# A two-layer graph network on one core: two PSUM banks for the hop rows, hops spread over eight half steps

**Profile.** The page is one execution under the profiler, slowest core; times in us unless marked ns, Lnnn a source line. Parts: engine busy times, 40 slices in busy tenths (PEclk is TensorE's granted clock), DMA queues, the critical chain, the costliest instruction groups (busy, mean ns, idle before and its releaser), DMA issues.

```text
span 3800.9 us, 83881 instructions
## 1 busy us (share of the span) xinstructions
PE 2516.7 (66%) x31810; PEld 2221.3 (58%) x31810; DVE 2207.4 (58%) x4538; ACT 1562.1 (41%) x2925; POOL 2174.5 (57%) x2188
## 2 busy tenths in 40 slices
PE   2357666666666666766763667777776776777776
PEld 2246656565555565656652556666666666666665
DVE  6456667666666666666542245555555555555554
ACT  0023333333333333333421235555555555555554
POOL 5565555555555545555572766555566656655665
PEclk6557777777777777777775689999999999999999
DMA  3223333333333333333432346555655655665553
GB/s 93 80 80 96 86 93 90 87 95 87 87 96 89 86 97 84 93 89 87 108 81 86 69 118 143 134 126 123 139 131 130 140 130 129 133 137 135 132 134 84
DMA packets 714677, 402.68 MB, mean 106 GB/s; under 512 B 573425, under 2 KB 678589, under 8 KB 714030
## 3 DMA queue, kind: packets, MB, share of 16 engines
q1 hardware_dynamic: 644648, 319.56, 33.4%
q0 software_dynamic: 69632, 77.73, 10.8%
HBM read 263.09 MB, written 133.99 MB: 104 GB/s over the span
## 4 chain that ended last, share of the span: by engine, by line
PE 33%; DVE 23%; issue 14%; ACT 13%; POOL 10%; DMA 5%; SPq 1%; DVEq 1%; ACTq 0%; POOLq 0%
PE psum L1434 10%; POOL rows L639 8%; DVE pick L1108 8%; PE psum L1479 5%; ACT away L720 5%; ACT stage L741 4%; PE psum L1522 4%; PE psum L1697 3%; DMA rows<-msg_table,src_idx 3%; PE psum L1461 3%; DVE onehot L948 3%; DVE in_list L1067 3%; PE psum L1526 2%; DVE slot_pick L1095 2%; PE psum L1562 2%
## 5 line engine op out<-in xcount | busy, mean ns | idle before, releaser
L639 POOL DMA_INDIRECT rows<-in_x,src_idx x896 | 909.2, 1015 | 355.3 <-issue 270.6
L639 POOL DMA_INDIRECT rows<-msg_table,src_idx x896 | 889.8, 993 | 334.2 <-issue 272.7
L1479 PE MATMUL psum<-table,slot_pick 125*128 125x192 bf16 x2400 | 454.4, 277 | 722.1 <-ACT stage L741 692.4
L741 ACT CAST stage<-psum 128x384 bf16<-128x384 f32 x1200 | 568.8, 474 | 819.8 <-PE psum L1479 812.2
L1095 DVE TENSOR_SCALAR slot_pick<-psum,part_col 125x512 bf16<-125x512 f32 x600 | 449.3, 749 | 417.9 <-PE psum L1461 416.5
L1479 PEld LDWEIGHTS psum<-table,slot_pick 125*128 125x128 bf16 x2400 | 169.0, 103 | 842.8 <-ACT stage L741 402.0
L720 ACT ACTIVATE away<-psum,part 128x512 f32<-128x512 f32 x384 | 264.0, 687 | 885.8 <-DVE pick L1108 885.8
L1522 PE MATMUL psum<-slots,pick 100*128 100x64 bf16 x9216 | 520.6, 203 | 12.8 <-ACT pick L724 9.5
L1108 DVE TENSOR_TENSOR pick<-psum,part_col 100x1024 bf16<-100x1024 f32 x384 | 468.4, 1220 | 93.2 <-PE psum L1500 92.6
L654 POOL DMA_INDIRECT list_rows<-x_parts,list_idx x192 | 191.9, 1000 | 548.4 <-PE psum L1526 516.7
L1522 PEld LDWEIGHTS psum<-slots,pick 100*128 100x128 bf16 x9216 | 453.6, 105 | 25.8 <-issue 18.0
(11 more groups left out here) (145 smaller groups left out, 3594.0 us busy)
## 6 DMA issues: line engine op xcount, KB each, us to landing
slot_rows<-stage SPq DMA_DIRECT2D x600, 192.0 KB
slots<-slot_rows SPq DMA_DIRECT2D x192, 600.0 KB
shared<-in_edge_attr SPq DMA_DIRECT2D x207, 256.0 KB
rows<-in_x,src_idx POOLq DMA_INDIRECT x896
rows<-msg_table,src_idx POOLq DMA_INDIRECT x896
x_parts<-table SPq DMA_DIRECT2D x1, 4687.5 KB
table<-msg_parts SPq DMA_DIRECT2D x1, 4687.5 KB
msg_parts<-shared SPq DMA_DIRECT2D x47, 96.0 KB
```

What stands on the lines that cost most here:

```text
L639: pool.indirect_dma_start(out=rows[:, h, k * d:(k + 1) * d], out_offset=None, in_=from_table, in_offset=bass.IndirectOffsetOnAxis(ap=src_i ...
L741: nc.scalar.copy(stage[:, b, part * hop_f:(part + 1) * hop_f], hop_ps).then_inc(s.staged, 1)
L1479: last = nc.tensor.matmul(hop_ps[:, i * d3:(i + 1) * d3], slot_pick[:, chunk % SLOTS, c * SLOT:(c + 1) * SLOT], table[:, chunk % hops * HO ...
```

**Old kernel.**

| what | value |
|---|---|
| median of 3 runs | 3789.17 us (3781.8 to 3798.72) |
| profiled execution | 3802.66 us, span 3800.9 us |
| busy TensorE (PE) | 2516.7 us, 66% |
| busy VectorE (DVE) | 2207.4 us, 58% |
| busy GpSimd (POOL) | 2174.5 us, 57% |
| busy ScalarE (ACT) | 1562.1 us, 41% |
| granted TensorE clock, mean | 0.817 |
| chain that ended last, by engine | PE 33%, DVE 23%, issue 14%, ACT 13%, POOL 10%, DMA 5% |

**Task.**

```python
def reference(x, src, dst, edge_attr, W1, b1, W2, b2, W_msg, b_msg, W_upd, b_upd, eps):
    # x 12500x64, 212500 edges sorted by dst, edge_attr 212500x64, all float32
    agg = segment_sum(x[src], dst)                                   # layer 0
    x = layernorm(x + relu((x + agg) @ W1 + b1) @ W2 + b2)
    msg = gelu(concat([x[src], edge_attr]) @ W_msg + b_msg)          # layer 1
    agg = segment_sum(msg, dst)
    return layernorm(x + gelu(((1 + eps) * x + agg) @ W_upd + b_upd))
```

**Modification.** Hop rows alternate between two banks (3 and 5 in layer 0, 3 and 6 in layer 1), so a hop waits for the copy of the last hop but one. To free them, layer 0's picked rows have one bank instead of two, and layer 1's transposed edge features share bank 4 with the message product. A slab's 50 hops are spread as 7, 6, 7, 6, 7, 6, 7, 4 over eight half steps instead of 8, 8, 8, 8, 8, 8, 2, 0; a slab's last four hops take the first five turns, and the next slab's first load is issued in that half step. Codes are spread, and one-hot matrices made, one place sooner in the order of TensorE, VectorE and ScalarE.

```diff
     def hops_of(j):
...
-        at = (k + 1) * slab_hops + TURNS * i
-        return list(range(at, min(at + TURNS, (k + 2) * slab_hops)))
+        n = [7, 6, 7, 6, 7, 6, 7, 4]
+        at = (k + 1) * slab_hops + sum(n[:i])
+        return list(range(at, at + n[i]))
+
+    def slab_ends(j):
+        all_of = hops_of(j)
+        return len(all_of) > 0 and all_of[-1] % slab_hops == slab_hops - 1

     def hops_at(j, turn):
         all_of = hops_of(j)
-        return all_of[len(all_of) * turn // TURNS:len(all_of) * (turn + 1) // TURNS]
+        turns_of = TURNS - 3 if slab_ends(j) else TURNS
+        return all_of[len(all_of) * turn // turns_of:len(all_of) * (turn + 1) // turns_of]
...
-        hop_ps = bank(3)[:, 0:hop_f]
-        pick_ps = [bank(4), bank(5)]
+        hop_ps = [[bank(3)[:, 0:hop_f], bank(5)[:, 0:hop_f]], [bank(3)[:, 0:hop_f], bank(6)[:, 0:hop_f]]]
+        pick_ps = bank(4)
         msg_ps, picked_ps = bank(4), bank(5)
...
-        eat_ps = bank(6)
+        eat_ps = bank(4)
...
             def half_step(n, j, store):
                 m = j - lead
-                if 0 <= m < n_e - 1:
+                if 0 <= m < n_e - 1 and not slab_ends(j):
                     load_slots(n, m + 1)
                 for at in hops_of(j):
                     if at % HOPS == HOPS - 1:
                         store_hop(n, at // HOPS)
-                if m == -1:
-                    load_slots(n, 0)
+                if slab_ends(j):
+                    load_slots(n, m + 1)
...
             def hop(n, at):
-                if at >= 1:
-                    pe.wait_ge(s.staged, at)
+                if at >= 2:
+                    pe.wait_ge(s.staged, at - 1)
...
             def pick_rows(n, hh, part, out_ps, fresh):
-                    if n == 0 and m >= SLOTS:
-                        pe.wait_ge(copied, m - SLOTS + 1)
+                    if n == 0 and m >= 1:
+                        pe.wait_ge(copied, m)
...
             def ea_turn(g):
+                if g >= SLOTS:
+                    pe.wait_ge(pre_ready, p_in_front(g))
...
             def edge_product(g):
                 else:
                     to, alone_in_bank = msg_ps, True
+                    pe.wait_ge(eat_ready, 2 * (g // 2) + 2)
...
             def half_step0(j):          # TensorE, layer 0
                 do_hops(0, j, 0)
                 if j >= 1:
                     sum_rows(g - 1)
+                if m >= 0:
+                    spread_codes(0, 2 * m + 1)
                 do_hops(0, j, 1)
...
                 if m >= 0:
-                    pick_rows(0, 2 * m, 1, to, False)
-                    spread_codes(0, 2 * m + 1)
+                    pick_rows(0, 2 * m, 1, pick_ps, False)
                 do_hops(0, j, 3)
...
                 sum_rows(g)
+                if 0 <= m + 1 < n_e:
+                    spread_codes(0, 2 * m + 2)
                 do_hops(0, j, 4)
...
                 do_hops(0, j, 5)
-                if 0 <= m + 1 < n_e:
-                    spread_codes(0, 2 * m + 2)
                 if m >= 0:
-                    pick_rows(0, 2 * m + 1, 0, to, False)
+                    pick_rows(0, 2 * m + 1, 0, pick_ps, False)
...
             def half_step0(j):          # ScalarE, layer 0
                 for k in (0, 1):
                     stage_hops(0, j, k)
+                if m >= 0:
+                    list_onehot(0, 2 * m + 1)
...
-                stage_hops(0, j, 2)
-                if m >= 0:
-                    list_onehot(0, 2 * m + 1)
...
```

More of the change, by code:

```diff
@@ L109, in p_of, with p_in_front @@
         return g if g < PRELUDE else PRELUDE + (g - PRELUDE) // 2
+    def p_in_front(g):
+        first = 2 * (g // 2)
+        return first if first <= PRELUDE else PRELUDE + (first - PRELUDE) // 2
     def p_at(c):
@@ L740, in stage_hops @@
                             act.wait_ge(L[0].stored[b], 16 * stores_of(b, n_slabs * hops))
-                    nc.scalar.copy(stage[:, b, part * hop_f:(part + 1) * hop_f], hop_ps).then_inc(s.staged, 1)
+                    nc.scalar.copy(stage[:, b, part * hop_f:(part + 1) * hop_f], hop_ps[n][at % 2]).then_inc(s.staged, 1)
             def copy_picked(m):
@@ L747, in copy_picked @@
                     act.wait_ge(s.summed, group_of_e(m - SLOTS) + 1)
-                nc.scalar.copy(picked[:, e, :], pick_ps[e]).then_inc(copied, 1)
+                nc.scalar.copy(picked[:, e, :], pick_ps).then_inc(copied, 1)
             def hidden(s, func, bias, j, n):
@@ L777, in half_step0 @@
                     stage_hops(0, j, k)
+                if m >= 0:
+                    list_onehot(0, 2 * m + 1)
                 if turn and j % 2 == 0:
                     hidden0(N[0], turn[0], turn[2])
+                for k in (2, 3):
+                    stage_hops(0, j, k)
                 if turn and j % 2 == 1:
                     keep_x1(N[0], turn[0], turn[2])
-                stage_hops(0, j, 2)
-                if m >= 0:
-                    list_onehot(0, 2 * m + 1)
-                for k in (3, 4, 5):
-                    stage_hops(0, j, k)
+                stage_hops(0, j, 4)
                 if 0 <= m + 1 < n_e:
                     list_onehot(0, 2 * m + 2)
-                stage_hops(0, j, 6)
+                for k in (5, 6):
+                    stage_hops(0, j, k)
                 if m >= 0:
@@ L828, in half_step1 @@
                     stage_hops(1, j, k)
+                if m >= 0:
+                    list_onehot(1, 2 * m + 1)
                 if turn and j % 2 == 0:
                     hidden1(N[1], turn[0], turn[2])
[L831 to L834, removed]
+                for k in (2, 3):
                     stage_hops(1, j, k)
@@ L837, in half_step1 @@
                     eat_copy(g + 2)
-                stage_hops(1, j, 5)
+                stage_hops(1, j, 4)
+                if 0 <= m + 1 < n_e:
+                    list_onehot(1, 2 * m + 2)
+                for k in (5, 6):
+                    stage_hops(1, j, k)
                 if g + 3 < n_groups:
                     eat_copy(g + 3)
-                stage_hops(1, j, 6)
-                if 0 <= m + 1 < n_e:
-                    list_onehot(1, 2 * m + 2)
+                gelu(g + 1)
                 stage_hops(1, j, 7)
-                gelu(g + 1)
                 if turn and j % 2 == 0:
@@ L1202, in half_step0 @@
                     add_group(0, g - 1)
+                if m >= 0:
+                    rank_onehots(0, 2 * m + 1)
+                slot_onehots(0, j, 1)
                 make_onehot(0, g + 1)
-                if turn and j % 2 == 1:
-                    scale0(N[0], turn[0], turn[2])
-                slot_onehots(0, j, 1)
                 for c in (2 * j, 2 * j + 1):
@@ L1211, in half_step0 @@
                     list_flag()
+                if turn and j % 2 == 1:
+                    scale0(N[0], turn[0], turn[2])
+                slot_onehots(0, j, 2)
                 if first:
@@ L1217, in half_step0 @@
                     find_over(un)
-                slot_onehots(0, j, 2)
-                if m >= 0:
-                    rank_onehots(0, 2 * m + 1)
                 slot_onehots(0, j, 3)
                 add_group(0, g)
-                if g + 2 < n_groups:
-                    make_onehot(0, g + 2)
+                if 0 <= m + 1 < n_e:
+                    rank_onehots(0, 2 * m + 2)
                 slot_onehots(0, j, 4)
@@ L1232, in half_step0 @@
                     merge_flags()
+                slot_onehots(0, j, 5)
+                if g + 2 < n_groups:
+                    make_onehot(0, g + 2)
                 if turn and j % 2 == 0:
                     center(N[0], turn[0], turn[2])
-                slot_onehots(0, j, 5)
-                if 0 <= m + 1 < n_e:
-                    rank_onehots(0, 2 * m + 2)
                 for k in (6, 7):
@@ L1286, in half_step1 @@
                 slot_onehots(1, j, 0)
+                if j >= 1:
+                    add_group(1, g - 1)
+                if m >= 0:
+                    rank_onehots(1, 2 * m + 1)
+                slot_onehots(1, j, 1)
                 if turn and j % 2 == 1:
                     scale1(N[1], turn[0], turn[2])
-                if j >= 1:
-                    add_group(1, g - 1)
                 make_onehot(1, g + 1)
-                slot_onehots(1, j, 1)
                 if m < 0:
                     before_add(g + 1)
[L1295 to L1298, removed]
+                for k in (2, 3, 4):
+                    slot_onehots(1, j, k)
                 add_group(1, g)
+                if 0 <= m + 1 < n_e:
+                    rank_onehots(1, 2 * m + 2)
                 if g + 2 < n_groups:
                     make_onehot(1, g + 2)
-                for k in (4, 5):
-                    slot_onehots(1, j, k)
+                slot_onehots(1, j, 5)
                 if turn and j % 2 == 0:
                     center(N[1], turn[0], turn[2])
[L1306 to L1309, removed]
+                for k in (6, 7):
+                    slot_onehots(1, j, k)
```

(51 more changed lines are left out.)

**Predicted.** No engine's work but the ring between the engines' fixed orders was taken to bound the kernel. A third of TensorE's 692 us wait, 230 us, was taken as saved: 3789 - 230 = about 3560 us, between 3390 and 3740.

**Outcome.** Run time went down by 14.7%.

The changed kernel takes 3234.95 us (median of 4 runs, 3229.34 to 3240.34), beside 3793.94 us for the kernel before (the median with a fourth run added to the three of the table above): a ratio of 0.853 (95% interval 0.8503 to 0.8558), 559 us less. The forecast was 3560 us, between 3390 and 3740: the direction held, the size did not.

A forecast was written before the change was run, and what follows sets the result against it.

The forecast's parts named there:

- the ring of waits: Both layers: the engines' fixed orders wait for each other and set the pace; TensorE busy 539 of 800 and 1072 of 1550 us.
- The chain of one-hot matrix, distances, copy and next hop: VectorE's one-hot matrix (1.24 us), ScalarE's distances (0.70) and list's matrix, copy of a hop (0.47), then TensorE's next hop (0.32).
- a third of the 692 us is really saved: Of TensorE's 692 us idle for the copy of hop rows, 230 us would come off the kernel's time.
- TensorE's 692 us before hops: TensorE's idle time before hops for the copy of hop rows, of 722 us before hops; most should leave TensorE.
- GpSimd's gathers as the floor: GpSimd is the next floor: 1.30 us x 1088 gathers, about 1410 us of layer 1's 1720.
- the price of 0.99 us for a gather: Time of one gather on GpSimd, with 0.30 us between gathers, used for layer 1's floor.
- the banks as the first gain: The second bank gives every hop a whole turn of slack, so most of TensorE's 692 us wait should leave.
- the sooner codes as a help to them: Codes spread sooner put the one-hot chain ahead of its use, helping most of the 692 us leave TensorE; no own size.
- half steps with two hops or none already ran at GpSimd's pace: Hops spread evenly let these half steps carry more work at no cost there: the second gain, given no size.
- the end of a slab: Strongest way to slower: last hops just ahead of first load stall TensorE 10 us or more in 24 slabs; about 3850 us.
- the sharing of banks: Layer 0's single pick bank and layer 1's edge transposes should cost little; no size given.

**Why the prediction had the direction and missed the size.**

**The main cause.** Before, TensorE's picks (the matmuls that take rows out of the slot and list buffers) came too late for GpSimd: GpSimd waited 844.3 us until a list buffer had been picked from, and no engine was full. The change took 806.7 us off that wait, and GpSimd, which with its pauses was already the fullest engine of both layers, now waits for hardly anyone. It gave back 219.0 us because its gathers became longer, most of it held behind VectorE's one-hot matrices (the last section has the trace). The difference, 588 us, is the gain (573 us between the two spans). Two parts of the change carry most of it, the order in layer 0 alone and the bank in both layers: putting back the old order of codes and one-hot matrices alone brought 228 us back, all in layer 0 (3462.5 us); making a hop wait for the copy of the hop before again brought 237 us back, half in each layer (3471.9 us). Putting back the uneven hops brought 103 us back (3337.8 us).

**Right: no engine bounded the kernel, the ring of waits did.** The chain of one-hot matrix, distances, copy and next hop was there in layer 0, and in the changed kernel the distances and the copy have each shrunk to 1% of the chain that ended last, from 5% and 4%.

**Right in kind, wrong in size: "a third of the 692 us is really saved".** This is the step that failed: 230 us were put down as saved, and 559 us were. That most of TensorE's 692 us before hops would leave was right (177 are left). The third was a guess on the wrong row. TensorE's wait before hops shows where the ring stopped, not what it cost: with the hop's old wait put back, TensorE still stood 609.3 us for copies, nearly the 692.4 of before, and the kernel was 329 us faster than the kernel before (3471.9 us against 3800.8 beside it). The wait that bounds the loss is the one of the engine that becomes the limit, GpSimd's 844.3 us for TensorE's picks. That row is a ceiling, and not yet a forecast: the trace of before could not tell how much of the wait would go (with the banks alone 532.5 us of it stayed), nor that the gathers would take 219 us more.

**Half right: GpSimd's gathers as the floor.** The floor was worked out for layer 1 only (about 1410 us of 1720), which leaves some 310 us in that layer and says nothing of layer 0. But layer 0 was the further from it: GpSimd was taken for 570 of 800 us there, pauses between gathers included, and for 79% in layer 1. Layer 0 gave 391 us (1728 to 1337, over 95 half steps), layer 1 gave 162 (1535 to 1373). And the price of 0.99 us for a gather did not hold in the changed kernel: the row gathers take 1.12 on the mean, which raises a half step's ten gathers from 10 x 1.30 = 13.0 to 10 x 1.42 = 14.2 us. Layer 0 now runs at 1337 / 95 = 14.1 us for a half step and layer 1 at 14.5.

**Wrong in weight: the banks as the first gain, the sooner codes as a help to them.** The banks alone make 3463.9 us, 60% of the gain, but the order alone makes 3585.4, and in layer 0 it does more than the banks (1489 against 1563 us over 95 half steps). With both banks and the old order, ScalarE's stall for VectorE only moved: TensorE waited 223.3 us for the copy of layer 0's picked rows, which sits behind the same stall, and 27.6 with the new order.

**Right in layer 1: "half steps with two hops or none already ran at GpSimd's pace", so the even spread is a gain.** From one pair of list gathers to the next, the half steps with few hops or none took 13.0 us (median) in layer 1 of the kernel before, which is that pace, and the full ones 17.4. In layer 0 they took 16.5 us, so there the sentence did not hold. The even spread alone makes 3631.9 us, a ratio of 0.957, and 129 us of it are in layer 1 (1535 to 1406), 46 in layer 0.

**Right: the end of a slab is harmless.** The fear was a stall of TensorE for the slab's first load. The picks of the changed kernel wait 0.9 us in all for slot rows. By its waits the sharing of banks is cheap too, though no run had it alone: TensorE's picks of layer 0 show no wait for the copy of the one pick bank, and the edge products wait 64.9 us for ScalarE's copy of the transposed edges, as a new wait in layer 1, where GpSimd sets the end.

**What to carry to other kernels.**

When engines of equal load wait for each other in a ring, find the one that will be the limit once the ring is loose, and take what that engine waits for as the ceiling of the gain; another engine's large wait may stay while the time falls. A second buffer frees one consumer of a stalled engine, and the next consumer behind the same stall takes the wait over: move the stalled engine's work too, so that it never stands in front of what others need. Work out the floor for each stage, not for one, and allow for the limiting engine's instructions becoming longer when another engine's order changes. An order that helps one stage may cost the next: this one gained 238 us in layer 0 and cost 14 in layer 1.

**What the runs showed of the hardware that was not expected.**

**Gathers became longer with the order of VectorE's work, not with the load on the DMA engines.** The median gather is 944 to 947 ns in every kernel. The means of the two layers' row gathers are 1015 and 993 ns before, 1014 and 989 with the banks alone, 1120 and 1121 with the change, and 1159 and 1151 with the new order alone, where layer 1 is no faster than before and the DMA engines moved 131 GB/s in it (133 in the kernel before). With the banks alone they moved 150 GB/s in layer 1, and its gathers stayed at 989 ns. Nor is it how busy GpSimd or VectorE is: with the new order alone GpSimd still waited 347 us for picks, and VectorE was busy for 53% of layer 1 (55% before). A long one in the changed kernel, GpSimd's timeline and then VectorE's (start us, us):

```profile
912.01 0.97 POOL L651 DMA_INDIRECT rows<-in_x,src_idx  x1 [0.30 <-issue]
913.28 2.46 POOL L651 DMA_INDIRECT rows<-in_x,src_idx  x1 [0.30 <-issue]
916.04 1.32 POOL L651 DMA_INDIRECT rows<-in_x,src_idx  x1 [0.30 <-issue]
```

```profile
912.83 1.23 DVE L1121 TENSOR_TENSOR pick<-psum,part_col 100x1024 bf16<-100x1024 f32 x1
913.97 0.95 DVE L961 TENSOR_TENSOR onehot<-iota_w,dst_loc 128x768 f32<-128x768 f32 x1
914.84 0.75 DVE L1108 TENSOR_SCALAR slot_pick<-psum,part_col 125x512 bf16<-125x512 f32 x1
915.50 0.57 DVE L1040 TENSOR_REDUCE ranks<-psum 128x4 f32<-128x400 f32 x1
```

The gather that began at 913.28 lasted until 915.74, which is 0.82 us after the end (914.92) of a one-hot matrix made of two operands in SBUF. The trace has many like it: of the changed kernel's 366 gathers longer than 1.2 us, 283 end between 0.81 and 0.83 us after such a matrix, L961, ends, and 61 more end so after L1033 or L1080, which also compare two operands in SBUF; none ends so after L1121, which reads one of its two from PSUM. The time over 944 ns of those that end so after the matrix is 282.5 us, beside 72.1 in the kernel before (136 of 194 long ones): 210 of the 219 us by which GpSimd's busy time rose. The Trainium skill's page "SBUF — State Buffer", section "Who interferes with whom", says that a VectorE instruction with two SBUF inputs contends with a GpSimd instruction that reads SBUF, and calls the port pair that the two share an exclusive lock. The gather reads its indices from SBUF, so the trace agrees, with a gather held until the matrix has ended. No run took the one-hot work away from the gathers, and why one is held that began well before the matrix, as here, stays open.

**TensorE's granted clock rose with the change.** In layer 0 it was 0.74 of full speed over 200 to 1000 us before and 0.87 after, a mix of the levels 1.2 and 2.4 GHz, and the matmuls that sum layer 0's picked rows took 291 ns on the mean instead of 364. With both banks and the old order they took 367, right behind the wait for the picked rows' copy. Part of what the order gives layer 0 may be this; no run separates the two. An estimate of the most: TensorE's busy time in a half step of layer 0 is about 11.9 of 16.6 us with both banks and the old order (1040.3 us in a stretch of 1450, at a granted clock of 0.75) and 10.6 of 14.1 in the changed kernel (940.3 in 1250, at 0.89); over 95 half steps that is some 125 us of the 238, if all of it had lain on the chain.
